# Gated cross-attention and mixture of experts: the slot products on VectorE, the constant rows filled in another order, the last chunk by halves

### What does this kernel compute?

```python
def reference(x, ctx_1024, g_xattn, g_ffn, ...):
    def _L0_xattn_ref(query, key, value, Wq, bq, Wk, bk, Wv, bv, Wo, bo):
        ...
        score = jnp.einsum('bhqd,bhkd->bhqk', q, k) / np.sqrt(HEAD_DIM)
        weights = jax.nn.softmax(score, axis=-1)
        attn = jnp.einsum('bhqk,bhkd->bhqd', weights, v)
        out = attn.transpose(0, 2, 1, 3).reshape(B, S, D)
        return out @ Wo + bo

    def _L0_ffn_ref(x, router_w, wg, wu, wd):
        ...
        capacity = max(1, int(CF * N / E))
        probs = jax.nn.softmax(xf @ router_w.T, axis=-1)
        topw, topi = jax.lax.top_k(probs, K)
        topw = topw / (topw.sum(-1, keepdims=True) + 1e-06)
        ...
        rank = jnp.arange(N * K) - starts[se]
        keep = rank < capacity
        pos = jnp.where(keep, rank, capacity)
        disp = jnp.zeros((E, capacity + 1, D), x.dtype).at[se, pos].set(xf[st])
        disp = disp[:, :capacity]
        g = jnp.einsum('ecd,edf->ecf', disp, wg)
        u = jnp.einsum('ecd,edf->ecf', disp, wu)
        eo = jnp.einsum('ecf,efd->ecd', jax.nn.silu(g) * u, wd)
        gathered = eo[se, jnp.minimum(pos, capacity - 1)]
        contrib = gathered * (sw * keep.astype(x.dtype))[:, None]
        out = jnp.zeros_like(xf).at[st].add(contrib)
        return out.reshape(B, L, D)
    x = x + jnp.tanh(g_xattn[0]) * _L0_xattn_ref(_layernorm(x, axis=-1), ctx_1024, ctx_1024, ...)
    x = x + jnp.tanh(g_ffn[0]) * _L0_ffn_ref(_layernorm(x, axis=-1), ...)
    return x
```

### What was edited?

It changes four things. VectorE multiplies `rhs` right behind `hits`, and GpSimd no longer does. Before the steps VectorE fills the constant rows of the first key buffer only, one half ahead of the first row statistics and one half behind; GpSimd fills those of the other two buffers after the first row scales. The down product of the last chunk is taken in two parts of its inner dimension, each half of the slots in a bank of its own, and each half is weighed and handed on by itself. The two scatters of the last chunk wait for the previous chunk's, but not for each other.

```diff
--- before.py
+++ after.py
@@ -242,6 +242,7 @@
         split_low = sem("split_low")
         waited = sem("waited")
         mrow_set = sem("mrow_set")
+        mrow_set2 = sem("mrow_set2")
         raw_in0 = sem("raw_in0")
 
         x_mm, x_out = sem("x_mm"), sem("x_out")
@@ -354,7 +355,9 @@
                     sp.wait_ge(qh_done, i + 1)
                     alone(sp)
                     if isinstance(i, int) and i < NBUF:
-                        sp.wait_ge(mrow_set, KC * NBUF)
+                        sp.wait_ge(mrow_set, KC)
+                        if i:
+                            sp.wait_ge(mrow_set2, KC * (NBUF - 1))
                     if due(i - 2):
                         sp.wait_ge(k_sc, PAIRS_B * (i - 2))
                     alone(sp)
@@ -493,6 +496,14 @@
                     nc.gpsimd.tensor_tensor(an[:], u[rr][:, 0, :, :], rb[:, rr, :, :], ALU.mult).then_inc(an_done, 1)
                 if active(i, -1):
                     row_scales(i + 1)
+                if isinstance(i, int) and i == -1:
+
+                    pool.wait_ge(sh1_done, 1)
+                    for n in range(1, NBUF):
+                        for a in range(KC):
+                            nc.gpsimd.memset(ka[n][HROWS * a + 32:HROWS * (a + 1), :, :],
+                                             -M_SCALE).then_inc(mrow_set2, 1)
+                    pool.wait_ge(mrow_set2, KC * (NBUF - 1))
                 if active(i, 0):
 
                     pool.wait_ge(kh_done, i + 1)
@@ -950,10 +961,13 @@
                     last = nc.vector.bn_aggr(mv1[:, c, :], st1[:, c, :])
                 last.then_inc(mv1_done, 1)
 
-            for n in range(NBUF):
-                for a in range(KC):
-                    nc.vector.memset(ka[n][HROWS * a + 32:HROWS * (a + 1), :, :], -M_SCALE).then_inc(mrow_set, 1)
-            dve.wait_ge(mrow_set, KC * NBUF)
+            def fixed_rows(a):
+
+                nc.vector.memset(ka[0][HROWS * a + 32:HROWS * (a + 1), :, :], -M_SCALE).then_inc(mrow_set, 1)
+
+            fixed_rows(0)
+            row_moments(0, 0, 0)
+            fixed_rows(1)
 
             def step(i, r, turn):
                 bB, bD, bE = i - LAG_B, i - LAG_D, i - LAG_E
@@ -987,7 +1001,7 @@
                         if due(i):
                             dve.wait_ge(q_stack, STACK * i)
                         nc.vector.tensor_copy(qh[:], q32[:]).then_inc(qh_done, 1)
-                    if t == 1 and active(i, -1):
+                    if t == 1 and active(i, -1) and due(i + 1):
                         row_moments(i + 1, r1, turn1)
                     if t == 2 and active(i, 0):
                         dve.wait_ge(p_out, uses(i, P_USES, P_K) + 1)
@@ -1304,16 +1318,6 @@
                         out=out_rows, out_offset=bass.IndirectOffsetOnAxis(ap=sidx[ep][:, t:t + 1], axis=0),
                         in_=y[par][:, c, :], in_offset=None, compute_op=ALU.add).then_inc(added, 16)
 
-            def slot_values(e):
-
-                pool.wait_ge(hits_done, e + 1)
-                if due(e):
-                    pool.wait_ge(hot_used, OHG * e)
-                nc.gpsimd.tensor_tensor(rhs[:], hits[:], tok_v[:].unsqueeze(2).to_broadcast([P, T, HI]),
-                                        ALU.mult).then_inc(rhs_done, 1)
-
-            pool.wait_ge(cp, CONSTS)
-            slot_values(0)
             pool.wait_ge(wts_in, 16)
             gather(0, 0, 0, 0, 0)
             gather(1, 1, 0, 0, 1)
@@ -1326,14 +1330,22 @@
                         gather(nn + 2, k % 2, e, ep, q + 2)
                     elif later(e):
                         gather(nn + 2, k % 2, e + 1, 1 - ep, q + 2 - CHUNKS)
-                    if q == 2 and later(e):
-                        slot_values(e + 1)
                     if due(nn):
                         q1 = (q - 1) % CHUNKS
                         scatter(nn - 1, (k - 1) % 2, ep if q else 1 - ep, q1)
 
+            def scatter_last(nn, par, ep, q):
+
+                pool.wait_ge(added, 32 * nn)
+                for c in range(CH):
+                    t = q * CH + c
+                    pool.wait_ge(y_done, nn + 1 + c)
+                    nc.gpsimd.indirect_dma_start(
+                        out=out_rows, out_offset=bass.IndirectOffsetOnAxis(ap=sidx[ep][:, t:t + 1], axis=0),
+                        in_=y[par][:, c, :], in_offset=None, compute_op=ALU.add).then_inc(added, 16)
+
             all_pairs(pool, pair)
-            scatter(E * CHUNKS - 1, 1, 1, CHUNKS - 1)
+            scatter_last(E * CHUNKS - 1, 1, 1, CHUNKS - 1)
             pool.wait_ge(added, 32 * E * CHUNKS)
 
         @block.tensor
@@ -1466,8 +1478,28 @@
                     help_now(2)
                     up(nn, par, ep, 3)
 
+            def down_last(nn, par, ep):
+
+                banks = (ps_y[par], ps_y[1 - par])
+                early, late = range(0, FC - 2), range(FC - 2, FC)
+                pe.wait_ge(y_done, nn - 1)
+                for part in (early, late):
+                    pe.wait_ge(hl_done, PAIRS * nn + (PAIRS if part is late else PAIRS - 1))
+                    for c in range(CH):
+                        if c and part is early:
+                            pe.wait_ge(y_done, nn)
+                        terms = [(hx, w, f) for f in part
+                                 for hx, w in ((hh[par], wh[ep]), (hl[par], wh[ep]), (hh[par], wl[ep]))]
+                        for k, (hx, w, f) in enumerate(terms):
+                            a = 2 * GW + f * D
+                            last = nc.tensor.matmul(banks[c][:, 0:D], hx[:, f, c * P:(c + 1) * P], w[:, a:a + D],
+                                                    start=(part is early and k == 0),
+                                                    stop=(part is late and k == len(terms) - 1))
+                        if part is late:
+                            last.then_inc(y_mm, 1)
+
             all_pairs(pe, pair)
-            down(E * CHUNKS - 1, 1, 1)
+            down_last(E * CHUNKS - 1, 1, 1)
 
         @block.scalar
         def _(act):
@@ -1535,8 +1567,17 @@
                         if m == 2 and q < PREP and later(e):
                             split_high(e + 1, 1 - ep, q)
 
+            def weigh_last(nn, par):
+
+                act.wait_ge(wsc_done, nn + 1)
+                act.wait_ge(added, 32 * (nn - 1))
+                for c in range(CH):
+                    act.wait_ge(y_mm, nn + 1 + c)
+                    nc.scalar.activation(y[par][:, c, :], ps_y[par if c == 0 else 1 - par][:, 0:D], ACT.Copy,
+                                         scale=wsc[nn % 3][:, c, :]).then_inc(y_done, 1)
+
             all_pairs(act, pair)
-            weigh(E * CHUNKS - 1, 1)
+            weigh_last(E * CHUNKS - 1, 1)
 
         @block.vector
         def _(dve):
@@ -1614,10 +1655,14 @@
             def slot_hits(e):
 
                 dve.wait_ge(place, 7 * e + 6)
-                if due(e):
-                    dve.wait_ge(rhs_done, e)
                 nc.vector.tensor_tensor(hits[:], je_x[:].unsqueeze(2).to_broadcast([P, T, HI]),
                                         slot_j[:].unsqueeze(1).to_broadcast([P, T, HI]), ALU.is_equal).then_inc(hits_done, 1)
+                dve.wait_ge(hits_done, e + 1)
+                if due(e):
+                    dve.wait_ge(hot_used, OHG * e)
+                nc.vector.tensor_tensor(rhs[:], hits[:], tok_v[:].unsqueeze(2).to_broadcast([P, T, HI]),
+                                        ALU.mult).then_inc(rhs_done, 1)
+
             def hot_group(e, g):
 
                 if g == 0:
```

### Where does the old version spend its time?

How to read it: one execution, slowest core, us unless ns; L and a number is a source line. 1 busy time by engine, 2 the same in 40 slices (tenths; PEclk the granted TensorE clock), 3 DMA queues, 4 the chain that set the end, 5 groups by cost and what they waited for, 6 DMA issues and landing times.

```text
span 1459.6 us, 34857 instructions
## 1 busy us (share of the span) xinstructions
PE 1271.2 (87%) x12816; PEld 951.6 (65%) x12816; DVE 1027.7 (70%) x1851; ACT 756.6 (52%) x1276; POOL 548.1 (38%) x609
## 2 busy tenths in 40 slices
PE   2889899999999999751498989989899998999995
PEld 1445555555555555430387878878788787888884
DVE  5878887888888888557775757747677676775331
ACT  3578777888888888632133333434334334343331
POOL 2234444454444544330213333343333332433322
PEclk9899999999999999955599999999999999999998
DMA  3245545555555554342212223223232232321212
GB/s 108 79 115 140 134 129 140 138 142 143 142 149 141 143 141 120 111 139 54 80 41 58 60 56 91 60 55 63 57 90 60 71 55 52 89 37 23 42 23 22
DMA packets 156367, 131.28 MB, mean 90 GB/s; under 512 B 32736, under 2 KB 143200, under 8 KB 156256
## 3 DMA queue, kind: packets, MB, share of 16 engines
q1 hardware_dynamic: 139744, 107.67, 26.6%
q0 software_dynamic: 15360, 21.31, 8.9%
q10 hardware_dynamic: 1152, 0.79, 0.2%
HBM read 71.38 MB, written 28.70 MB: 69 GB/s over the span
## 4 chain that ended last, share of the span: by engine, by line
PE 39%; DMA 4%; POOL 3%; issue 2%; ACT 2%; DVE 1%; POOLq 0%; DVEq 0%
PE ps_g L1413 13%; PE ps_u L1413 12%; PE ps_y L1427 12%; DMA out_rows<-y,sidx 4%; PE ps_i L1367 1%; POOL rhs L1312 1%; POOL got L1287 1%; PE ps_z L1397 1%; ACT wh L1483 1%; POOL out_rows L1303 1%; ACT hh L1514 1%; ACT y L1493 0%; ACT sg L1525 0%; DVE mask L1559 0%; DVE cnt L1564 0%
## 5 line engine op out<-in xcount | busy, mean ns | idle before, releaser
L982 DVE TENSOR_REDUCE mx<-ps_s 128x4 f32<-128x1024 f32 x256 | 312.3, 1220 | 40.3 <-PE ps_s L568 36.5
L1525 ACT ACTIVATE sg<-ps_g 128x512 f32<-128x512 f32 x160 | 95.4, 596 | 458.7 <-PE ps_u L1413 457.1
L1303 POOL DMA_INDIRECT out_rows<-y,sidx x80 | 151.7, 1896 | 403.4 <-ACT y L1493 220.7
L772 ACT ACTIVATE pT<-ps_k 128x1024 f32<-128x1024 f32 x256 | 260.8, 1019 | 74.0 <-PE ps_k L583 72.7
L1747 DVE SCALAR_TENSOR_TENSOR hs<-ps_u,sg 128x512 f32<-128x512 f32 x160 | 110.3, 689 | 171.1 <-ACT sg L1525 170.4
L1413 PE MATMUL ps_g<-zh,wh 128*128 128x256 f16 x640 | 179.2, 280 | 1.3 <-DVE zl L1703 1.3
L1413 PE MATMUL ps_g<-zh,wl 128*128 128x256 f16 x640 | 179.2, 280 | 0.0
L1413 PE MATMUL ps_g<-zl,wh 128*128 128x256 f16 x640 | 179.2, 280 | 0.0
L1413 PE MATMUL ps_u<-zh,wh 128*128 128x256 f16 x640 | 178.8, 279 | 0.0
L1413 PE MATMUL ps_u<-zl,wh 128*128 128x256 f16 x640 | 178.6, 279 | 0.0
L1413 PE MATMUL ps_u<-zh,wl 128*128 128x256 f16 x640 | 178.5, 279 | 0.0
(11 more groups left out here) (193 smaller groups left out, 2732.3 us busy)
## 6 DMA issues: line engine op xcount, KB each, us to landing
xt<-in_x SPq DMA_DIRECT2D x32, 256.0 KB, 4.6
cT<-in_ctx SPq DMA_DIRECT2D x32, 256.0 KB, 2.9
qa<-qh SPq DMA_DIRECT2D x128, 64.0 KB, 3.2
ka<-kh SPq DMA_DIRECT2D x128, 64.0 KB, 2.4
xr<-in_x SPq DMA_DIRECT2D x32, 256.0 KB, 2.8
rb<-rinv SPq DMA_DIRECT2D x32, 256.0 KB
out_rows<-x SPq DMA_DIRECT2D x32, 256.0 KB, 2.3
rows<-zr SPq DMA_DIRECT2D x32, 256.0 KB, 2.3
```

The source lines that it names most:

```text
L772: nc.scalar.activation(pT[:, t % NPT, :, :, :].rearrange("p a c q -> p (a c q)"), ps_k[:], ACT.Exp, scale=SM_SCALE / M_SCALE).then_inc(p_d ...
L982: nc.vector.tensor_reduce(mx[:, t // 4, :, :, t % 4].rearrange("p c a -> p a c"), ps_s[:].rearrange("p (a c k) -> p a c k", a=KC, c=TC), A ...
L1303: nc.gpsimd.indirect_dma_start(out=out_rows, out_offset=bass.IndirectOffsetOnAxis(ap=sidx[ep][:, t:t + 1], axis=0), in_=y[par][:, c, :], i ...
```

### What were the times without the change?

| what | value |
|---|---|
| time, median of 3 runs | 1459.31 us (1451.95 to 1464.7) |
| the profiled execution | 1461.41 us, span 1459.6 us |
| TensorE busy | 1271.2 us (87%), mean granted clock 0.94 |
| VectorE busy | 1027.7 us (70%) |
| ScalarE busy | 756.6 us (52%) |
| GpSimd busy | 548.1 us (38%) |
| `rhs` on GpSimd (line 1312), 8 times | median 2354 ns, longest 3175 ns |
| mean of one gate, up, down product (lines 1413, 1413, 1427) | 280, 279, 274 ns |
| first cast of a context tile (line 806) starts | 6.50 us |
| expert stage | about 700 us to the end |

### What was expected?

TensorE was taken to bound the kernel in the expert stage. Savings of 46 (waits and clock) + 1 (expert 0) + 8 (start) + 3 (end) = 58 us took 1459.3 to 1401 us, range 1388 to 1420.

### Did it help?

Change in run time: -4.1%.

| | before | after |
|---|---|---|
| time, median of 4 runs each | 1461.43 us (1451.95 to 1464.7) | 1398.67 us (1396.49 to 1405.93) |
| the profiled execution's span | 1459.6 us | 1404.2 us |
| TensorE busy, mean granted clock | 87%, 0.940 | 90%, 0.954 |
| VectorE busy | 1027.7 us | 1022.8 us |
| GpSimd busy | 548.1 us | 542.1 us |

The ratio is 0.9589, with a 95% interval from 0.9531 to 0.9648: 60 us less, 51 to 69. The profiled execution after is the slowest of the four, so its span shows 55 us of them.

The account below looks back on a forecast made before the run.

Parts of the forecast that it names:

- 46 us: Expert stage: VectorE's product ends seven TensorE waits for `rhs` and most of the slow clock, 30 + 16 us.
- 30.0 us of waits: Expert stage: TensorE's 7 waits for `rhs`, once per expert after the first, 4.3 us each, would go.
- some 16 us of clock: Gate and up products after the seven waits: most of the half clock's cost, estimated at up to 18 us, goes.
- a single place in the chain of waits: Two groups of twelve products after one wait: 2.67 and 2.56 us instead of 1.32, so half clock costs 2.6 us.
- The strongest way to a slower kernel: VectorE already late: waits stay, seven chunks each pay 1.5 and 2.6 us more; 1477 us; slower by over 1%: 0.01.
- the prediction had counted 3 us: Expert stage: `hs` of the next pair, behind VectorE's product, is ready some 3 us before TensorE asks for it.
- The first statistics: Start: held until 14.33 us by six memsets; with one ahead, the x tile should have landed by 5.5 to 6.5.
- the forecast 8: Start: everything behind the first statistics moves up about 8 us, perhaps less where a weight load lands last.
- the forecast 3: End: the last scatter waited 3.08 us for the one before; side by side saves about 3 us.
- the down product by halves: End: gains nothing, since the last two scatters are held by the previous chunk's, not by `y`.
- Expert 0: First expert: the product still precedes the slot sums, but is shorter than GpSimd's; saves about 1 us.

### Why was the prediction right?

The main cause of the measured 60 us is that VectorE, and no longer GpSimd, multiplies the slot values. That ends seven waits of TensorE and the half clock that followed them. With this part alone the kernel took 1411.4 us against 1459.0, 45 us less by the ratio. The prediction gave it 46 us, and 1401 us for all; 1398.7 were measured. The start changed alone gave 6.6 us, and the scatters side by side 3.2 us by the traces; with the 45 these are 55 us, inside the 51 to 69 that were measured for the whole.

**Why the waits were there.** GpSimd works in the order of its queue. In the chunk where the product was due, it stood behind a scatter that waited for another scatter's landing, and behind two gathers. The timeline of the kernel before shows it, VectorE's row of the product's input first, then GpSimd's rows, with 5.16 us of idle time on the landing of a scatter:

```profile
759.71 1.48 DVE L1619 TENSOR_TENSOR hits<-je_x,slot_j 128x1280 f16<-128x1280 f16 x1
...
764.12 2.59 POOL L1303 DMA_INDIRECT out_rows<-y,sidx  x1 [5.16 <-DMA out_rows<-y,sidx]
767.01 1.02 POOL L1287 DMA_INDIRECT got<-rows,gidx  x1 [0.30 <-issue]
768.34 1.28 POOL L1287 DMA_INDIRECT got<-rows,gidx  x1 [0.30 <-issue]
769.64 2.34 POOL L1312 TENSOR_TENSOR rhs<-hits,tok_v 128x1280 f16<-128x1280 f16 x1
```

The input was ready at 761.2 us, 8.4 us before GpSimd came to it. So 2.34 us of work cost TensorE a wait of 5.2 us. Where a product stands in a queue cost more than how long it takes.

**Waits and clock, taken apart.** The prediction took 30.0 us of waits from one row, and inferred some 16 us of clock from a single place in the chain of waits and from the means of 280 and 274 ns. The chain behind each of the seven waits confirms the sum. In the kernel before it reads, behind the first wait and the fifth (the sums, then the gate and the up group):

```profile
772.04 1.03 PE ps_i L1367 x16
...
1136.64 1.02 PE ps_i L1367 x16
1137.66 2.58 PE ps_g L1413 x12
1140.24 1.31 PE ps_u L1413 x12
```

The waits were 5.2, 5.2, 5.2, 3.8, 3.6, 3.8 and 3.0 us. Slot sums, gate and up group behind them took 6.26, 6.25, 6.24, 5.06, 4.91, 6.26 and 5.06 us, against 3.33 us after the change: 16.7 us more, 1.6 to 2.9 us for each wait. Together 46.7 us, where the expert stage, from the first gate to the last up product, lost 47.3. An idle spell of TensorE cost half as much again in the clock as in itself. That one place could stand for all seven was in part luck: it was among the dearest (2.6 us for its two groups, 2.9 with the sums), and the 16 us were a round figure below seven times 2.6.

**It is the wait, not GpSimd's load.** With GpSimd still doing its product, into a tile that nobody reads, the time was 1414.4 us, and the expert stage as short as without it (668.5 and 669.3 us). With the product left on GpSimd but ahead of the gathers, which takes no work off it, 23 us were gained: waits of 12.9 us and 4.9 us of clock stayed, and the expert stage was 19.3 us above the kernels without the wait.

**VectorE had the room.** The strongest way to a slower kernel was that VectorE was already late in that chunk. It was not: 1.49 us for the product, as its input of the same shape (1.48) had said, and the next gated values `hs`, which have to leave their bank before TensorE fills it again, were done 5.5 us ahead (757.7 against 763.2 us), where the prediction had counted 3 us. It did not count the nearer one: the first `hot`, which the slot sums need and which stands behind the product as well, was done at 759.5 us, 1.7 us ahead of the sums, where it had been 3.3 us ahead before. By these figures a product longer by more than 1.7 us would have brought a wait back, an estimate.

**The start: one term wrong, the size not settled.** The first statistics were forecast to wait for the x tile until 5.5 to 6.5 us, read from the first context tile. The context tile was asked for 1 us later than the x tile and behind another load, and so was no good measure: the x tile landed, and the statistics began, at 3.65 us. What waits for them first on ScalarE and TensorE moved up 10.5 us, not 8. With the start changed alone the time fell 6.6 us (1.6 to 11.7), so the forecast 8 stands within the interval. Whether all of the 10.5 us reach the end can't be told: up to the first gate product kernels with the same start differ by 7 to 9 us.

**The end.** The last scatter no longer waits 3.08 us for the one before it, and from the last up product to the end of the span 3.0 us are saved, as the forecast 3. The prediction said that the down product by halves adds nothing, since the previous chunk's scatter holds the last one. With the halves the last values came 1.3 us earlier than without them, and the last scatter 0.1 us.

**Expert 0.** The product in front of the first sums became 1.49 us long on VectorE, instead of 3.17 on GpSimd. Beside GpSimd's, VectorE had needed 6.89 us for the four groups of `hot`; after the change, 4.76. But now they stand behind the product, on the same engine. From the end of `hits` to the list of slots are 7.3 us instead of 7.9: 0.6 us, where 1 was forecast.

### What carries over to other kernels?

A short operation in a queue that also issues waiting transfers ends when the queue comes to it; look at when its input was ready before looking at its length. Price an idle spell of TensorE with the groups behind it in the chain of waits, and against the mean length of the same product elsewhere. And where the wait can't be taken away, a shorter one is worth more than its length: in the traces of this kernel, moving the product ahead of two gathers cut the waits by 17 us and the clock's loss by 12. Before an operation is moved to another engine, count the room of everything that will stand behind it there, and not of one value alone: here the nearest had 1.7 us left.

### What did the runs show of the hardware?

- TensorE's clock after a wait. The granted clock has two levels, 2.4 GHz and 1.2; a group of twelve products took 1.31 us at the one and up to 2.67 at the other. It was at the lower level behind all seven waits of 3.0 to 5.2 us. With waits of 1.1, 1.2, 2.3 and 2.3 us it stayed up, behind another of 2.3 us and one of 3.6 us it fell. The same length, 2.3 us, had both outcomes. Two waits that every kernel here has, 3.0 to 3.4 us for a `cnt` at the first expert and 2.1 to 3.2 us ahead of the last down product, had low products behind them too. In the expert stage no gate, up or down product stood at the lower level but behind one of these waits or in the first 6 us of the stage. The Trainium skill, "TensorE: Matmul & The Clock Gate", What's actually happening, states that there are only these two levels. The traces agree: the groups between the two lengths, such as 2.11 us, are mixed from products of 0.42 and 0.27 us.
- GpSimd's products hold VectorE. Beside one of 2.45 us a VectorE scale of 128x2 elements took 2.30 us instead of 0.22, and the longest low part of the hidden values took 3.06 us before the change and 0.69 after it. The timeline of the kernel before, VectorE's row and GpSimd's:

```profile
1044.66 3.06 DVE L1727 TENSOR_TENSOR hl<-hs,hh 128x512 f16<-128x512 f32 x1
1044.82 2.35 POOL L1312 TENSOR_TENSOR rhs<-hits,tok_v 128x1280 f16<-128x1280 f16 x1
```

  The Trainium skill, "SBUF — State Buffer", SBUF: two separate sides, says that the port pair that VectorE and GpSimd share is an exclusive lock: whichever instruction starts first has it to its end, also where VectorE's has two inputs in SBUF and GpSimd's reads SBUF. The traces agree that one blocks the other: the 3.06 us operation, and three more of 2.27 to 3.03 us at the later experts, all end 0.6 us behind the end of GpSimd's product. Which had the pair first the records do not settle: two of the four VectorE operations start 0.12 to 0.16 us ahead of the product on record, and were held all the same. In the expert stage it cost no time: with GpSimd's product kept for nobody the stage was as short.
- Six memsets of constant rows took 1.76 us each on VectorE, 2.25 apart, and four of the same size 7.41 us on GpSimd, 1.85 each.
